# Norm and ranks between the heads, seam and state part in another order, five exponentials as powers on GpSimd

## The diff under test

- Tiles: `norms` is cut in two. Its product (`sum_of_decays`) stands between `first_head` and `second_head`; the reciprocal follows after the ranks. Weighing and `attention_out` stand ahead of the reciprocals, and the statistics of tile i + 2 move from batch 0 to batch 2. The output projection waits for `ranked`, not for `chosen_done`.
- State part: the convolution moves from VectorE to GpSimd; the last product is made once for 32 rows, copied, and spread to the four groups of rows by four matmuls with the identity.
- Seam: in the last batch the low half of the first pair's z comes first on VectorE, the second weight splits move ahead of the last heads, `expand_last` and the last weighing move behind chunks 2 and 3 of pair 0, and the first two loads of down weights wait for chunks of pair 0.
- Pairs: the five exponentials of tiles 30 and 31 in pairs 5, 7 and 11 become powers of e on GpSimd; in pair 7 VectorE copies the sums out of PSUM for them. The plan is cut into six pieces in pairs 12 to 15. GpSimd reads the owners of the last pair ahead of the next gather.

```diff
@@ -233,6 +235,7 @@
         gs, at_, ls, ws = (carve(H * Q)[0:Q].rearrange("p (h l) -> p h l", h=H) for _ in range(4))
         xs = carve(D)[0:Q]
+        ys = carve(D)[0:Q]
@@ -284,10 +287,11 @@
             sem("ranked"), sem("rank_done"), sem("gate_sum"), sem("whole"), sem("col_done"), sem("row_a"), sem("row_b"))
         pay_done, chosen_done = sem("pay_done"), sem("chosen_done")
-        ssd_pe, ssd_act, ssd_dve = sem("ssd_pe"), sem("ssd_act"), sem("ssd_dve")
+        ssd_pe, ssd_act, ssd_dve, ssd_conv_done = sem("ssd_pe"), sem("ssd_act"), sem("ssd_dve"), sem("ssd_conv_done")
+        euler_done, sums_done = sem("euler_done"), sem("sums_done")
         init, soft_sum, soft_max = sem("init"), sem("soft_sum"), sem("soft_max")
         NSOFT = len(ATANH) + 6
-        SSD_X, SSD_A, SSD_C = 2, 3, 12
+        SSD_X, SSD_A, SSD_C = 2, 3, 9
@@ -532,8 +536,10 @@
                     sp.wait_ge(twin_out, 16)
                     sp.wait_ge(v_ready, B)
+                    sp.wait_ge(gu_ready, 2)
                 if p == 1:
                     sp.wait_ge(o_ready, B)
+                    sp.wait_ge(gu_ready, FC)
@@ -564,7 +570,7 @@
 
             tile(0), tile(1), tile(2)
-            sp.wait_ge(ssd_act, 3)
+            sp.wait_ge(ssd_act, 4)
@@ -788,22 +794,25 @@
             def ssd_mix():
                 pe.wait_ge(norm_done, 1)
-                pe.wait_ge(ssd_dve, SSD_C)
+                pe.wait_ge(ssd_conv_done, SSD_C)
                 for a in range(NH):
                     last = mm(M[0:Q, a * 8 * Q:(a + 1) * 8 * Q], cT[:, 2 + a, :],
                               cbd[:, a, :, :].rearrange("p h l -> p (h l)"))
                 last.then_inc(ssd_pe, 1)
-                pe.wait_ge(ssd_dve, SSD_C + 1)
+                pe.wait_ge(ssd_dve, SSD_A + 1)
                 for a in range(NH):
                     last = nc.tensor.transpose(M[0:Q, a * P:(a + 1) * P], cT[:, 4 + a, :], ident)
                 last.then_inc(ssd_pe, 1)
                 pe.wait_ge(ssd_act, 2)
-                pe.wait_ge(ssd_dve, SSD_C + 2)
+                pe.wait_ge(ssd_dve, SSD_A + 2)
                 for h in range(H):
-                    for b in range(TB):
-                        last = mm(M[b * Q:(b + 1) * Q, h * HD:(h + 1) * HD], ws[:, h, :], xs[:, h * HD:(h + 1) * HD])
+                    last = mm(M[0:Q, h * HD:(h + 1) * HD], ws[:, h, :], xs[:, h * HD:(h + 1) * HD])
                 last.then_inc(ssd_pe, 1)
                 pe.wait_ge(ssd_act, 3)
+                for b in range(TB):
+                    last = mm(M[b * Q:(b + 1) * Q, 0:D], ident[0:Q, 0:Q], ys)
+                last.then_inc(ssd_pe, 1)
+                pe.wait_ge(ssd_act, 4)
@@ -861,7 +870,7 @@
                         pe.wait_ge(norm_done, i - 1)
                     if runs(i - 3):
-                        pe.wait_ge(chosen_done, i - 1)
+                        pe.wait_ge(ranked, i - 2)
@@ -980,7 +989,6 @@
                     pe.wait_ge(lg_done, NT - 2)
                     sum_a(NT - 2)
-                    expand_last(NT - 1)
@@ -1002,6 +1010,7 @@
 
                 if p == 0:
+                    expand_last(NT - 1)
@@ -1016,6 +1025,7 @@
                     sum_a(NT - 1)
                 if p == 7:
+                    pe.wait_ge(sums_done, 2)
@@ -1023,7 +1033,7 @@
                 if p == 11:
                     sum_decay_and_rank(NT, NT - 1)
-                if p == 13:
+                if p == 15:
@@ -1194,6 +1204,8 @@
                 copy(xs, M[0:Q, 0:D]).then_inc(ssd_act, 1)
                 act.wait_ge(ssd_pe, 5)
+                copy(ys, M[0:Q, 0:D]).then_inc(ssd_act, 1)
+                act.wait_ge(ssd_pe, 6)
@@ -1247,7 +1259,11 @@
                     if b == 0 and isinstance(i, int) and i == 2:
                         ssd_out()
-                    if b != 0 and runs(i):
+                    if b == 3 and isinstance(i, int) and i == NT - 1:
+                        e = nc.scalar.value_load(pair_expert(0), min_val=0, max_val=E - 1)
+                        high_b(0, e, 0)
+                        high_b(0, e, 1)
+                    elif b != 0 and runs(i):
@@ -1323,12 +1339,16 @@
             def early(p, s):
                 e = nc.scalar.value_load(pair_expert(p), min_val=0, max_val=E - 1)
-                high_b(p, e, 0)
                 if p == 0:
                     decays(NT - 2)
                     gate_exp(NT - 3)
+                else:
+                    high_b(p, e, 0)
                 silu2(p, 0)
-                high_b(p, e, 1)
+                if p == 0:
+                    take_rp(NT - 1, TB - 1)
+                else:
+                    high_b(p, e, 1)
@@ -1338,17 +1358,10 @@
             def ending_a(p):
 
-                if p == 5:
-                    soft_exp(NT - 1)
-                    gate_exp(NT - 2)
-                if p == 7:
-                    decays(NT - 1)
                 if p == 8:
                     take_ynT(NT - 1)
                 if p == 10:
                     take_z3T(NT - 1)
-                if p == 11:
-                    gate_exp(NT - 1)
@@ -1613,9 +1626,21 @@
 
             def norms(j):
+                sum_of_decays(j)
+                inverse_norm(j)
+
+            def take_sums(j):
+
+                dve.wait_ge(cum_ready, j + 1)
+                V.tensor_copy(sums[:, 0, :], M[:, 0:H]).then_inc(sums_done, 1)
+                V.tensor_scalar(sums[:, 1, :], M[:, 0:H], -1.0, None, ALU.mult).then_inc(sums_done, 1)
+
+            def sum_of_decays(j):
                 dve.wait_ge(c2_ready, j + 1)
                 dve.wait_ge(ep_done, j + 1)
                 V.tensor_tensor(dtv[:, 8, :], M[:, 0:H], dtv[:, 6, :], ALU.mult).then_inc(norm_done, 1)
+
+            def inverse_norm(j):
@@ -1751,40 +1776,45 @@
-            def plan_pairs():
...
-            def plan_singles():
...
+            def plan_rest(k):
+
+                if k == 0:
+                    dve.wait_ge(cnt_ready, 1)
+                    step(V.tensor_scalar(cnti[:, 0, :], M[:, 0:E], float(P - 1), None, ALU.add))
+                    step(V.tensor_scalar(cnti[:, 0, :], cnti[:, 0, :], P.bit_length() - 1, None, ALU.logical_shift_right))
...
+                if k == 1:
+                    step(V.tensor_tensor(left[:, :], pairs_e, early_taken[:, 0:E], ALU.subtract))
...
+                if k == 2:
+                    step(V.tensor_tensor(taken[:, 0:E], early_taken[:, 0:E], late_taken[:, :], ALU.add))
...
+                if k == 3:
+                    step(V.tensor_tensor(past[:, 1, :], past[:, 0, :], jump[:, 0, :], ALU.mult))
...
+                if k == 4:
+                    step(V.tensor_scalar(past[:, 2, :], cum[:, 1, :], number, None, ALU.is_le))
...
+                if k == 5:
+                    step(V.tensor_tensor(base[:, :], early_taken[:, 0:1], number, ALU.add))
...
@@ -1799,8 +1829,7 @@
                 dve.wait_ge(ssd_dve, ssd_steps[0])
 
-            def ssd_conv():
-
+            def ssd_inputs():
@@ -1810,22 +1839,6 @@
                 ssd_step(V.tensor_tensor(at_, dtv[0:Q, 5, :].unsqueeze(2).broadcast_to([Q, H, Q]), le, ALU.mult))
                 assert ssd_steps[0] == SSD_A
-                taps = prm("convw").rearrange("p (c k) -> p c k", k=KC)
-
-                def tap(n):
-                    return taps[:, :, n:n + 1].broadcast_to([P, NC, Q])
-
-                ssd_step(V.tensor_tensor(cv[:, 0], xp[:, :, 0:Q], tap(0), ALU.mult))
-                for n in range(1, KC):
-                    ssd_step(V.tensor_tensor(cv[:, 1], xp[:, :, n:n + Q], tap(n), ALU.mult))
-                    ssd_step(V.tensor_tensor(cv[:, 0], cv[:, 0], cv[:, 1], ALU.add))
-                ssd_step(V.tensor_tensor(cT, cv[:, 0], prm("convb").unsqueeze(2).broadcast_to([P, NC, Q]), ALU.add))
-                n8 = P // HD
-                for a in range(NH):
-                    last = V.tensor_tensor(cbd[:, a], cT[:, a, :].unsqueeze(1).broadcast_to([P, n8, Q]),
-                                           cst("bm8").unsqueeze(2).broadcast_to([P, n8, Q]), ALU.mult)
-                ssd_step(last)
-                assert ssd_steps[0] == SSD_C
@@ -1833,11 +1846,16 @@
                 dve.wait_ge(ssd_act, 1)
                 ssd_step(V.tensor_tensor(ws, gs, ls, ALU.mult))
-                dve.wait_ge(ssd_act, 3)
+                dve.wait_ge(ssd_act, 4)
+
+            def last_batch(i, b):
+                return b == TB - 1 and isinstance(i, int) and i == NT - 1
 
             def to_keys(i, b):
                 nxt, two = following(i, b), following(i, b, 2)
                 soft_now = b == 3 and runs(i - 1)
+                if last_batch(i, b):
+                    low_z(0, 0)
@@ -1869,17 +1887,15 @@
                 if b == 1 and runs(i - 1):
                     statistics2(i - 1)
+                if b == 0 and runs(i - 1):
+                    weigh(i - 1)
+                    attention_out(i - 1)
                 if runs(nxt[0]):
                     reciprocals(*nxt)
                 if soft_now:
```

(140 more changed lines are left out.)

## What the kernel has to compute

```python
attn = softmax(scores); x = x + attn @ v -> out projection
conv_out = sum(xp[:, k:k + s, :] * conv_w[:, k] for k in range(4)) + conv_b
dt = softplus(dt + dt_bias)                       # exp(-|.|) and a series
A = A_param * dt; cumA = cumsum(A, axis=1)
norm = exp(cumA) * cumsum(exp(-cumA), axis=1)
out = Y[0] / norm                                 # Y[0]: the batch element 0 alone
top_w, sel = top_k(logits, 2); top_w = softmax(top_w)
out = out + gates[:, e] * ((silu(xf @ w_gate[e]) * (xf @ w_up[e])) @ w_down[e])
```

## Where the time went without the edit

| | us |
|---|---|
| median of 3 runs | 1454.3 (1450.34 to 1455.21) |
| the profiled execution | 1450.36, span 1448.6 |
| PE busy | 1359.7 (94%) |
| DVE busy | 1066.1 (74%) |
| ACT busy | 962.8 (66%) |
| POOL busy | 769.6 (53%) |

### Profiler output for the unedited kernel

One profiled execution on the slowest core, in us unless ns is written; L12 is line 12 of the kernel. 1 busy time (PEld: TensorE's weight loads), 2 busy tenths in 40 slices (PEclk: granted clock), 3 DMA queues, 4 the chain that ended last, 5 costly groups with the idle time before them and its releaser, 6 DMA issues. The chain is left out here.

```text
span 1448.6 us, 53361 instructions
## 1 busy us (share of the span) xinstructions
PE 1359.7 (94%) x16654; PEld 1232.5 (85%) x16654; DVE 1066.1 (74%) x4217; ACT 962.8 (66%) x2683; POOL 769.6 (53%) x1345
## 2 busy tenths in 40 slices
PE   7979999999999999999999999689999999998997
PEld 6858888888888888888888888689889899998997
DVE  4657788888778878878888887566667766666775
ACT  4637777777767767777777776456757566666664
POOL 4515656656655665665566565434444454543554
PEclk9979999999999999999999999899999999999999
DMA  6212544554433333343333332335545555555786
GB/s 195 68 38 72 183 144 141 173 163 136 124 98 95 97 120 97 98 121 94 95 108 112 93 92 64 122 108 133 166 125 159 158 172 147 157 168 164 221 255 191
DMA packets 94235, 190.71 MB, mean 132 GB/s; under 512 B 18480, under 2 KB 60976, under 8 KB 88592
## 3 DMA queue, kind: packets, MB, share of 16 engines
q1 hardware_dynamic: 78448, 170.64, 36.1%
q0 software_dynamic: 15680, 18.76, 7.4%
HBM read 158.92 MB, written 31.65 MB: 132 GB/s over the span
## 5 line engine op out<-in xcount | busy, mean ns | idle before, releaser
L606 PE MATMUL sc<-late_room 128*128 128x256 f32 (+1 forms) x2578 | 351.6, 292 | 26.2 <-DVE late_hidden L1969 13.9
L606 PEld LDWEIGHTS sc<-late_room 128*128 128x128 f32 x2578 | 329.4, 194 | 34.0 <-issue 23.5
L1145 ACT ACTIVATE early_room<-early_room,nmx 128x257 f32<-128x257 f32 x512 | 255.7, 502 | 70.0 <-DVE nmx L1482 59.8
L1482 DVE CUSTOM_DVE_ANT_0 early_room<-sc,early_room 128x257 f32<-128x257 f32 x512 | 192.4, 422 | 75.9 <-PE sc L606 69.0
L1121 ACT ACTIVATE early_room<-v_p 128x512 f32<-128x512 f32 x256 | 152.7, 596 | 138.8 <-PE km L606 116.8
L2193 POOL TENSOR_TENSOR ctx_lo<-ctx,ctx_hi 128x516 fp32r<-128x516 f32 x128 | 166.6, 1302 | 103.5 <-ACT ctx_hi L1121 103.5
L2292 POOL DMA_INDIRECT out<-late_rows,oi x56 | 90.7, 1620 | 167.8 <-DMA out<-late_rows,oi 113.2
L606 PE MATMUL km<-ctx_hi,wkh 128*128 128x256 f32 x512 | 160.3, 313 | 0.6 <-ACT rp L1121 0.4
L606 PE MATMUL km<-ctx_lo,wkh 128*128 128x256 f32 x512 | 146.0, 285 | 0.0
L606 PE MATMUL km<-ctx_hi,wkl 128*128 128x256 f32 x512 | 145.5, 284 | 0.0
L606 PE MATMUL v_p<-wvh,ctx_hi 128*128 128x256 f32 x512 | 144.1, 281 | 0.0
(11 more groups left out here) (260 smaller groups left out, 3548.1 us busy)
## 6 DMA issues: line engine op xcount, KB each, us to landing
late_room<-d_split SPq DMA_DIRECT2D x43, 1536.0 KB
ctx<-in_ctx SPq DMA_DIRECT2D x128, 258.0 KB, 2.8
early_room<-in_mask SPq DMA_DIRECT2D x512, 32.1 KB, 1.7
d_split<-pieces SPq DMA_DIRECT2D x24, 512.0 KB
pieces<-in_wd SPq DMA_DIRECT2D x24, 256.0 KB
wg<-in_wg SPq DMA_DIRECT2D x8, 704.0 KB
wu<-in_wu SPq DMA_DIRECT2D x8, 704.0 KB
early_room<-in_x SPq DMA_DIRECT2D x32, 128.0 KB, 2.0
```

Of the source, the lines that this page charges most:

```text
L606: return nc.tensor.matmul(out, lhsT, rhs, start=start, stop=stop)
L1145: nc.scalar.activation(pr[:, g, :], sm[:, g, :], ACT.Exp, bias=nmx[:, g:g + 1], scale=-1.0, accum_out=rsum[:, g:g + 1]).then_inc(exp_done, 1)
L1482: V.tensor_tensor_reduce(sm[:, g, :], SC[g][:, 0:S], msk[:, b, :], -1.0, 3.0e38, ALU.add, ALU.min, nmx[:, g:g + 1]).then_inc(max_done, 1)
```

## Forecast, written ahead of the run

The prediction took TensorE, busy 94% of the span, to set the pace. Its terms 15 + 1 + 6 + 5 - 1 = 26 us off 1454.3 gave 1428 us, range 1412 to 1444.

## On the chip

| | before | after |
|---|---|---|
| median, us | 1452.98 (1450.34 to 1455.21, 4 runs) | 1407.83 (1405.98 to 1410.03, 4 runs) |
| profiled execution | 1450.36, span 1448.6 | 1410.03, span 1408.2 |
| PE busy | 1359.7 (94%) | 1354.6 (96%) |
| DVE, ACT, POOL busy | 1066.1, 962.8, 769.6 | 1054.4, 954.4, 785.2 |

The page's granted clock of TensorE is 0.986 (0.984 before).

What follows compares the result with a forecast made beforehand.

Steps and rivals of the forecast that it cites:

- Tiles, 15 us forecast: Attention tiles, output projection: most of TensorE's waits of 13.5 us in 13 tiles and 4.1 us in 11 go, 15 us gained.
- the step named first: Attention tiles: norm and ranks come between the heads, ahead of the reciprocal, and the projection waits for the first rank operation only.
- State part, 1 us gain forecast: State part: the 32x16 matmuls, 1.83 us in 121 records, shrink to a quarter, plus a copy and four matmuls; 1 us gained.
- The conflict: State part: the convolution moves to GpSimd ahead of the split the next keys need; counted within the 1 us gain.
- Seam, 6 us forecast: Seam: chunk 0 starts 5.38 us late, chunk 2 another 2.52; earlier low half of z and weight splits gain 6 us.
- Pairs, 5 us less 1 us forecast: Pairs: three lose table loads of 1.28 us and those back to Silu, plan pieces shorten a wait: 5 us, less 1 us.
- The prediction's 1 us for this: Pairs: GpSimd powers of 16 elements take longer than 0.57 us, and pair 7 needs two in series; 1 us lost.
- one wait of 2.7 us: Pairs: cutting the plan into six pieces removes most of one 2.7 us wait; 5 us together with the table loads.
- The strongest way to a slower kernel: Pairs 5 and 7: if power time grows with elements, three cost about 9 us each; 1466 us, slower 0.05.

## Looking back

### Why the prediction was wrong

The prediction had the direction right, and two of its terms (tiles and seam) about right in size. Its 1428 us, range 1412 to 1444, lies above the measured 1407.83 us because in the pairs it paid for moves that gained next to nothing in sum and gave no price to the one that gained most.

**Main cause.** Two things make up most of the 45 us. In the tiles TensorE lost its wait of up to 1.1 us at each output projection: with all of the tiles' order undone the kernel took 1430.07 us. In the pairs GpSimd now reads the owners of the finished pair (token and factor of each row) ahead of the next gather: with that one read put back the kernel took 1429.32 us, and with it alone, in the kernel before, 1436.12 us where the kernel before took 1449.66.

**Tiles, 15 us forecast: 18.4 us in the traces, but not by the step named first.** The prediction gave the gain to norm and ranks between the heads, with the weighing beside it. With norm and ranks put back alone the kernel took 1409.80 us and the tiles kept their pace (761.74 us for 28 of them, 761.44 after, 779.88 before). So what starts earlier is enough by itself: the weighing, ahead of the reciprocals, where VectorE had been idle for 0.72 us, and the 0.6 us of statistics that left that batch. The wait was labelled with the norm because the norm stood near the end of VectorE's queue; with less in that queue ahead of it, the norm came in time without being moved. How the weighing and the statistics share the gain was not measured, and norm and ranks between the heads were not tried alone. An estimate from the rows before: the second head and the reciprocal that they pass stand about 0.4 us ahead of the ranks, less than the wait of 1.06 us there.

**State part, 1 us gain forecast: no gain, about 1 us lost in these two traces.** The small matmuls did shrink (121 records to 32), and waits of TensorE beside them went, but TensorE waited 5.32 us for a split of context on GpSimd that stands behind the convolution there, and y of tile 0 was scaled at 99.46 us, not 98.51. The conflict was named in the prediction and its price set too low. The size of the loss is uncertain: that mark lies at 96.33 and 98.51 us in the two traces with the old state part and at 98.38 to 100.72 us in the six with the new one.

**Seam, 6 us forecast: 6.3 us.** From the transposes of pair 0's z to those of pair 1's it took 14.18 us before and 7.84 after. The wait of 5.38 us ahead of chunk 0 went, and 8 matmuls that spread ranks (1.14 us) moved from ahead of the second mark to behind it; the wait of 2.52 us ahead of chunk 2 fell to 0.19 us behind that mark, where it paid for them, so that up to pair 2's z the gain is 6.1 us. With the two first loads of down weights let loose again the stretch was 9.82 us, so some 2 us of it is the loads kept out of the way, which the prediction had not priced apart.

**Pairs, 5 us less 1 us forecast: 15.3 us from pair 1 on.** This is the step that failed. The five exponentials, which the forecast paid for, are worth nothing in sum: with them back on ScalarE the kernel took 1408.03 us. As powers they save table loads in pairs 5 and 11 (3.0 and 2.1 us), and give it back in pair 7 (5.6 us), where two powers of 16 elements took 5.83 us in series and TensorE waited 4.92 us. Its granted clock was then 0.50, the lower level, from 1020.16 to 1026.99 us: a group of 12 matmuls that takes 1.61 us took 2.91 us. The prediction's 1 us for this was the mis-sized term. The plan in six pieces was not tried alone: its one wait of 2.7 us went (the longest of that kind in the pairs from 935 us on is 0.6 us after), and the four stretches from pair 13's z on took 55.45 us, against 56.90 with the plan whole and the owners moved.

The missing term is the owners. Before, ScalarE stood 20.1 us at the scaling of the rows that go out, 16.8 us of it under the name issue, because the copy of the owners it scales by was queued on GpSimd behind two gather issues of about 1 us each and what precedes them. Behind that scaling stand, in ScalarE's queue, the copy of the next pair's z and the Silu, so VectorE's product came late and TensorE waited for that. The change moves the copy ahead; after it ScalarE waited 1.1 us in all, and undisturbed pairs went from 12.72 to 12.43 us. With this move alone the pairs from pair 1 on took 366.88 us, as with the whole change (366.58), against 381.85 before; the rest of the change without it took 389.20. There pair 7 is as long as after (21.20 and 21.48 us from z to z), and pair 5, where a power then stands ahead of the owners, takes 17.43 us against 13.46.

The prediction gave the move no term. It took one wait of 2.7 us for VectorE's products out of the list of TensorE's waits before (960 to 1330 us); the first line of that list holds twenty more:

```profile
PE sc L606 <- DVE late_hidden L1969: 13.1, 20, 1.7
```

What made the products late is named in ScalarE's list of waits in the same trace, not in TensorE's. And not all of the price was a wait of TensorE: with the move alone its idle time in the pairs fell by 8.4 us, the pairs by 15.7.

The Trainium skill, page "PSUM — Partial Sum Buffer", section "Engine vs sequencer instructions", says that the queues of ScalarE, VectorE and GpSimdE are strictly first in, first out. The traces agree: with the owners' read put back, GpSimd's copy of 0.19 us started at 1057.24 us, behind gathers issued at 1054.02 and 1055.32, and ScalarE's copy of z at 1058.24, behind the scaling that waited for it 4.65 us.

On table loads the page "ScalarE: Activation LUTs" of the Trainium skill, section "What ACT_TABLE_LOAD costs", gives 1283 ns for the load and 1380 ns more for a drain. The load agrees (1.28 us in every row shown here); a drain of that length does not show: in pair 7, with the exponentials on ScalarE, a copy ends at 1015.79 us, the load starts at 1015.81 and the first exponential at 1017.10.

The strongest way to a slower kernel, powers whose time grows with their elements, was half true: 16 elements took about 3 us, not 0.57 and not 9.

### What to carry to other kernels

When a change reorders one queue, list the waits of every engine that the moved instruction releases, not only those of the engine that sets the pace: a copy of 0.19 us behind two gather issues cost 13.5 us here by itself, and 21.5 us where powers stood ahead of it in some pairs too. Where the trace says issue ahead of an instruction that needs another engine's small result, look for that result in the other engine's queue. And a wait that carries the name of the last link of a queue is paid for by all that stands ahead of it; the cheapest cure may be far from the name.

### What the runs showed of the hardware

A power on GpSimd took 0.54 to 0.60 us for 128x1 and 2.90 to 3.16 us for 128x16, so neither one price nor a price by the element. The convolution's products and sums of 128x192 took 0.5 to 0.6 us there (the first 1.02) and 0.36 us on VectorE before, with two longer ones (1.34 and 0.69).
